# Rebuilding the first sequence's pass of an adaLN transformer block: banks, rope sums, gates and input loads

### Which function is being tuned?

```python
mod = (_silu(L0_c) @ L0_wmod).reshape(8, 6, 1, -1)
sa, ca, ga, sb, cb, gb = (mod[:, i] for i in range(6))
ga = (2 * (ga >= 0) - 1) * jnp.maximum(jnp.abs(ga), 0.25)
gb = (2 * (gb >= 0) - 1) * jnp.maximum(jnp.abs(gb), 0.25)
h = _layernorm(x) * (1 + ca) + sa
# attention on h: kv_latent = h @ w_kv_down; k_c, v_c from it; q_c = h @ w_q_down @ w_q_up
# k_r, q_r = rope(h @ w_k_rope), rope(h @ w_q_rope), the same for every head
# scores = [q_c, q_r] . [k_c, k_r] / sqrt(32); softmax; out = (attn @ v_c) @ w_out
x = x + ga * attention(h)
h = _layernorm(x) * (1 + cb) + sb
# up_gate = h @ W1.T; up_lin = h @ W3.T; hidden = fwht(silu(up_gate) * up_lin); out = hidden @ W2.T
x = x + gb * ffn(h)
```

### What does the change do?

In the stacks the content rows start at partition 48 in place of 64, so the 16 unused rows are gone, and so are their clears. In the first pass each task has a PSUM bank of its own list, the rope sums are made by VectorE, half of the rope staging copies are issued by ScalarE, and half of the first stack's rope copy is made by ScalarE. The raw gates come before the max tiles and the later modulation among them; two gate intermediates are written to PSUM. The weights' waits are split by weight. Sequences 2 to 7 were loaded in the first pass; now sequence 2 is loaded there and one more at the end of each later pass.

```diff
-    CONTENT_AT = P // 2
+    CONTENT_AT = 3 * HD
...
+        ROPE_PARTS = ((r_hi, r_hi), (r_hi, r_lo), (r_lo, r_hi))
+        FIRST_BANKS = {
+            "hT0": (SCB, []), "hT1": (SCB + 1, []), "kvrope": (SCB + 2, []), "q0": (MISC, [(mod_sb, 2)]),
+            "k0": (SCB, [(h_ready, 1)]), "v0": (MISC, [(lo_done, 1)]), "q1": (SCB + 2, [(kv_lo_done, 1), (rope_mul, 2)]),
+            "k1": (PVB, [(w_hi_done, 3), (wq_lo_done, 1)]), "v1": (SCB, [(lo_done, 2)]), "maxT0": (MISC, [(v_evac, 1)]),
+        }
...
+            def bank(self, name):
+                return FIRST_BANKS[name][0] if self.kinds == FIRST else MISC
...
+            def load_x(b):
+                wait(sp, x_rest, 16 * (b - 2))
+                sp.dma_start(x[:, b, :, :], x_in[b].rearrange("(t p) d -> p t d", p=P)).then_inc(x_rest, 16)
...
-                    stage_rope(k.b + 1)
+                    stage_rope(k.b + 1, (0, 1) if k.cur else (0,))
                     load_stack(k.b + 1, 0, k.cur)
-                if k.kinds == FIRST:
-                    sp.wait_ge(mod_psum, 2)
-                    load_ones(NG - 1)
...
-                if not k.cur:
+                if k.kinds == FIRST:
                     sp.wait_ge(gate_sb, 1)
                     sp.dma_start(gates_dram, gate_row).then_inc(gates_sent, 16)
-                    for b in range(2, B):
-                        sp.dma_start(x[:, b, :, :], x_in[b].rearrange("(t p) d -> p t d", p=P)).then_inc(x_rest, 16)
+                    sp.wait_ge(mod_psum, 2)
+                    load_ones(NG - 1)
+                    load_x(2)
                     sp.wait_ge(w_lo_done, 1)
-                    sp.dma_start(hada[:, :], hada_in).then_inc(x_rest, 16)
+                    sp.dma_start(hada[:, :], hada_in).then_inc(hada_sb, 16)
                     sp.wait_ge(gates_sent, 16)
+                elif k.b + 3 < B:
+                    load_x(k.b + 3)
...
# TensorE, first pass
-                    if k.kinds == FIRST and s == 0:
-                        pe.wait_ge(mod_sb, 2)
                     if k.kinds == FIRST and s == 3:
+                        pe.wait_ge(w_hi_done, 1)
+                        pe.wait_ge(w_lo_done, 1)
+                    if k.kinds == FIRST and s == 4:
+                        pe.wait_ge(wq_lo_done, 1)
+                    if k.kinds == FIRST and s == 5:
                         pe.wait_ge(w_hi_done, 2)
                         pe.wait_ge(w_lo_done, 2)
-                    if k.kinds == FIRST and s == 4:
-                        pe.wait_ge(wq_lo_done, 1)
                     if k.kinds == FIRST and s == 6:
+                        raw_gates()
+                    if k.kinds == FIRST and s == 10:
+                        pe.wait_ge(gate_sb, 1)
+                    if k.kinds == FIRST and s == 12:
                         later_modulation()
-                    if k.kinds == FIRST and s == 5:
-                        raw_gates()
...
+                        if k.kinds == FIRST and (mg, qt, j) == (0, 0, J // 2):
+                            pe.wait_ge(rope_half, 1)
...
# ScalarE, first pass
+                    if k.kinds == FIRST and s == 5:
+                        act.wait_ge(rlo_done, 1)
+                        for part, sources in enumerate(ROPE_PARTS):
+                            nc.scalar.dma_start(rope_rows[HD * part:HD * (part + 1), 1, :].bitcast(f32),
+                                                sources[1][HD:2 * HD, :].bitcast(f32)).then_inc(rope_staged, 16)
+                    if k.kinds == FIRST and s == 10:
+                        act.wait_ge(rope_staged, STAGED)
+                        nc.scalar.copy(stack[0][0:3 * HD, J // 2:J, :, :],
+                                       rope_rows.bitcast(f32).rearrange("p (o a) s -> p o a s", o=1)
+                                       .to_broadcast([3 * HD, J // 2, 2, S])).then_inc(rope_half, 1)
...
# VectorE
-                gate_in = ps[0:B, SCB + 1, :]
-                nc.vector.tensor_scalar(gate_sign, gate_in, 0.0, 2.0, ALU.is_ge, ALU.mult).then_inc(gate_step, 1)
+                gate_in, gate_tmp = ps[0:B, SCB + 1, :], ps[0:B, MAXB + 2, :]
+                nc.vector.tensor_scalar(gate_tmp, gate_in, 0.0, 2.0, ALU.is_ge, ALU.mult).then_inc(gate_step, 1)
                 dve.wait_ge(gate_step, 1)
-                nc.vector.tensor_scalar(gate_sign, gate_sign, -1.0, None, ALU.add).then_inc(gate_step, 1)
+                nc.vector.tensor_scalar(gate_sign, gate_tmp, -1.0, None, ALU.add).then_inc(gate_step, 1)
                 dve.wait_ge(gate_step, 2)
-                nc.vector.tensor_tensor(gate_row, gate_in, gate_sign, ALU.mult).then_inc(gate_step, 1)
+                nc.vector.tensor_tensor(gate_tmp, gate_in, gate_sign, ALU.mult).then_inc(gate_step, 1)
                 dve.wait_ge(gate_step, 3)
-                nc.vector.scalar_tensor_tensor(out=gate_row, in0=gate_row, scalar=0.25, in1=gate_sign,
+                nc.vector.scalar_tensor_tensor(out=gate_row, in0=gate_tmp, scalar=0.25, in1=gate_sign,
                                                op0=ALU.max, op1=ALU.mult).then_inc(gate_sb, 1)
...
+                    nc.vector.tensor_tensor(rope_s[:, :], ps[LAT + PART:P, bank, :], trig[LAT + PART:P, :], ALU.mult).then_inc(rope_mul, 1)
                     wait(dve, kv_hi_done, k.b + 2)
                     nc.vector.tensor_tensor(kv[LAT:P, :], ps[0:LAT, bank, :], kv[0:LAT, :].bitcast(f32), ALU.subtract).then_inc(kv_lo_done, 1)
-                    nc.vector.tensor_tensor(rope_s[:, :], ps[LAT + PART:P, bank, :], trig[LAT + PART:P, :], ALU.mult).then_inc(rope_mul, 1)
+                    if k.kinds == FIRST:
+                        turned = rope_c[0:PART, :]
+                        dve.wait_ge(rope_mul, 2)
+                        nc.vector.tensor_tensor(r_hi[:, :], turned, rope_s[:, :], ALU.add).then_inc(rhi_done, 1)
+                        dve.wait_ge(rhi_done, 1)
+                        nc.vector.tensor_tensor(turned, turned, rope_s[:, :], ALU.add).then_inc(rope_added, 1)
+                        dve.wait_ge(rope_added, 1)
+                        nc.vector.tensor_tensor(r_lo[:, :], turned, r_hi[:, :].bitcast(f32), ALU.subtract).then_inc(rlo_done, 1)
...
# GpSimd
-            def clear_hole(g):
-                nc.gpsimd.memset(stack[g][0:CONTENT_AT, :, :, :].bitcast(f32), 0.0).then_inc(holes_clear, 1)
...
-            for g in range(NG - 1):
-                clear_hole(g)
-            deviation(0)
-            for i, (lo, raw, hi) in enumerate(((wkr_lo, wkr_raw, wkr_hi), (wb_lo, wb_raw[:, :], wb_hi))):
+            def weights_lo(i, lo, raw, hi):
                 pool.wait_ge(w_hi_done, i + 1)
                 nc.gpsimd.tensor_tensor(flat(lo[:, :, :]), raw, flat(hi[:, :, :]).bitcast(f32), ALU.subtract).then_inc(w_lo_done, 1)
+            weights_lo(0, wkr_lo, wkr_raw, wkr_hi)
+            deviation(0)
...
                 h_lo_parts(k.b + 1)
...
-                if k.nxt:
+                if k.kinds == FIRST:
+                    weights_lo(1, wb_lo, wb_raw[:, :], wb_hi)
+                if k.cur and k.nxt:
                     wait(pool, rope_staged, STAGED * (k.b + 1))
...
                 if k.kinds == FIRST:
-                    pool.wait_ge(mod_psum, 2)
-                    clear_hole(NG - 1)
-                    for g in range(2):
-                        copy_rope(0, g, False)
+                    copy_rope(0, 0, False, J // 2)
+                    copy_rope(0, 1, False)
                     pool.wait_ge(ones_set, 16 * NG)
```

More of the change, by code:

```diff
@@ L140, in adaln_block @@
             ("hid_lo", [P, HT, S], f32r))
-        first_in_sb, wmod_a, wmod_b, w_in, trig_in_sb = (sem(n) for n in ("first_in_sb", "wmod_a", "wmod_b", "w_in", "trig_in_sb"))
-        x_first, x_second, x_rest = sem("x_first"), sem("x_second"), sem("x_rest")
+        first_in_sb, wmod_a, wmod_b, wq_in_sb, wb_in_sb, trig_in_sb = (
+            sem(n) for n in ("first_in_sb", "wmod_a", "wmod_b", "wq_in_sb", "wb_in_sb", "trig_in_sb"))
+        x_first, x_second, x_rest, hada_sb = (sem(n) for n in ("x_first", "x_second", "x_rest", "hada_sb"))
         silu_c = sem("silu_c")
@@ L148, in adaln_block @@
         gate_psum, gate_step, gate_sb, gates_sent = (sem(n) for n in ("gate_psum", "gate_step", "gate_sb", "gates_sent"))
-        consts, ones_set, holes_clear = sem("consts"), sem("ones_set"), sem("holes_clear")
+        consts, ones_set = sem("consts"), sem("ones_set")
         stats_done, aggr_done, eps_added, rstd_done = (sem(n) for n in ("stats_done", "aggr_done", "eps_added", "rstd_done"))
@@ L162, in adaln_block @@
         rope_copied = [sem(f"rope_copied{g}") for g in range(NG)]
+        rope_half = sem("rope_half")
         hi_done, lo_done = sem("hi_done"), sem("lo_done")
@@ L307, in _ @@
             sp.dma_start(wmod_sb[:, :, 0:2 * D], wmod_rows[:, :, 0:2 * D]).then_inc(wmod_a, 16)
-            sp.dma_start(wq_raw[:, :], wq_in).then_inc(w_in, 16)
-            sp.dma_start(wb_raw[:, :], wb_in).then_inc(w_in, 16)
```

(51 more changed lines are left out.)

### Where does the old version spend its time?

The page is one execution under the profiler, slowest core; times in us unless marked ns, Lnnn a source line. Parts: engine busy times, 40 slices in busy tenths (PEclk is TensorE's granted clock), DMA queues, the critical chain, the costliest instruction groups (busy, mean ns, idle before and its releaser), DMA issues.

```text
span 855.7 us, 12423 instructions
## 1 busy us (share of the span) xinstructions
PE 811.5 (95%) x4324; PEld 549.2 (64%) x4324; DVE 524.8 (61%) x923; ACT 457.0 (53%) x853; POOL 406.2 (47%) x306
## 2 busy tenths in 40 slices
PE   2778999999999999999999999999999999999997
PEld 2435555565565565565555554457898988989887
DVE  2476777877867777777777767477334343343332
ACT  1205677767767767767767767664133242242321
POOL 7573555465466366366366474137414234133211
PEclk9957999999999999999999999999999999999999
DMA  5295364464454554544644647200001001001010
GB/s 176 37 157 116 54 98 59 80 83 64 77 78 63 83 72 66 88 66 70 87 62 71 89 58 148 91 20 20 31 1 31 30 1 31 0 31 31 0 32 25
DMA packets 40529, 52.99 MB, mean 62 GB/s; under 512 B 12360, under 2 KB 23880, under 8 KB 40480
## 3 DMA queue, kind: packets, MB, share of 16 engines
q1 hardware_dynamic: 40224, 52.11, 35.6%
q10 hardware_dynamic: 256, 0.26, 0.2%
HBM read 16.39 MB, written 4.47 MB: 24 GB/s over the span
## 4 chain that ended last, share of the span: by engine, by line
PE 80%; DMA 7%; ACT 6%; DVE 3%; POOL 2%; issue 2%; SPq 0%; ACTq 0%; POOLq 0%; DVEq 0%
PE ps L478 30%; PE ps L590 13%; PE ps L504 12%; PE ps L582 11%; PE ps L650 11%; DMA stack<-neg_max 6%; ACT probs L714 3%; PE ps L484 1%; POOL stack L1032 1%; PE ps L541 1%; ACT h_hi L673 1%; DMA w_raw<-w2t 1%; ACT h_raw L668 1%; ACT neg_max L745 1%; ACT pv_sb L678 1%
## 5 line engine op out<-in xcount | busy, mean ns | idle before, releaser
L916 DVE TENSOR_REDUCE maxima<-ps 128x1 f32<-128x512 f32 x512 | 320.0, 682 | 101.6 <-PE ps L582 99.4
L714 ACT ACTIVATE probs<-ps 128x512 f32<-128x512 f32 x512 | 273.0, 608 | 122.0 <-PE ps L590 121.8
L590 PE MATMUL ps<-stack 113*128 113x512 f32 x512 | 217.4, 428 | 9.9 <-DMA stack<-neg_max 8.6
L582 PE MATMUL ps<-stack 112*128 112x512 f32 x512 | 208.9, 415 | 1.3 <-DVE maxima L916 1.3
L590 PEld LDWEIGHTS ps<-stack 113*128 113x128 f32 x512 | 96.7, 190 | 142.1 <-ACT probs L714 68.4
L504 PE MATMUL ps<-probs,v_ones 128*32 128x512 f32 x1024 | 136.4, 605 | 0.0
L764 ACT ACTIVATE silu_sb<-ps 128x512 f32<-128x512 f32 x64 | 38.3, 598 | 164.0 <-PE ps L478 164.0
L1041 POOL CAST stack<-rope_rows 48x4096 fp32r<-48x4096 f32 x32 | 115.7, 3619 | 13.2 <-DMA rope_rows<-r_hi 9.6
L582 PEld LDWEIGHTS ps<-stack 112*128 112x128 f32 x512 | 99.9, 196 | 24.2 <-DVE maxima L916 7.4
L957 DVE TENSOR_TENSOR hid<-ps,silu_sb 128x512 f32<-128x512 f32 x64 | 44.2, 690 | 93.3 <-PE ps L478 86.7
L1012 POOL TENSOR_TENSOR h_lo<-h_raw,h_hi 128x512 fp32r<-128x512 f32 x32 | 40.9, 1288 | 95.7 <-ACT h_hi L673 95.4
(11 more groups left out here) (109 smaller groups left out, 1028.5 us busy)
## 6 DMA issues: line engine op xcount, KB each, us to landing
stack<-parts SPq DMA_DIRECT2D x96, 256.0 KB, 7.5
x<-x_in SPq DMA_DIRECT2D x8, 512.0 KB, 10.7
attn<-pv_sb SPq DMA_DIRECT2D x32, 128.0 KB
inv<-inv_dram SPq DMA_DIRECT2D x16, 256.0 KB
out<-x SPq DMA_DIRECT2D x7, 512.0 KB, 3.1
gate_now<-gates_dram SPq DMA_DIRECT2D x16, 128.0 KB, 4.3
wmod_sb<-wmod SPq DMA_DIRECT2D x1, 1024.0 KB, 10.0
rope_rows<-r_hi SPq DMA_DIRECT2D x32, 32.0 KB, 2.0
```

The source lines that it names most:

```text
L582: nc.tensor.matmul(ps[:, MAXB + max_turn[at], :], stack[mg][0:MROW, j, 0, qt * P:(qt + 1) * P], stack[mg][0:MROW, j, 1, :], start=True, st ...
L590: nc.tensor.matmul(ps[:, SCB + sc_turn[at], :], stack[g][0:MROW + 1, j, 1, kt * P:(kt + 1) * P], stack[g][0:MROW + 1, j, 0, :], start=True ...
L714: nc.scalar.activation(probs[:, s % 2, j, :], ps[:, SCB + sc_turn[J * s + j], :], ACT.Exp, scale=SCALE).then_inc(exp_done, 1)
L916: nc.vector.tensor_reduce(out=maxima[mg % 2][:, qt, j:j + 1], in_=ps[:, MAXB + max_turn[at], :], axis=AX.X, op=ALU.max).then_inc(max_free, 1)
```

### How fast was the old version?

| | before |
|---|---|
| median of 3 runs | 860.49 us (860.36 to 860.83) |
| the profiled execution: time, span | 857.46 us, 855.7 us |
| busy over the span: PE, DVE, ACT, POOL | 95%, 61%, 53%, 47% |
| busy between 110 and 210 us: PE, DVE | 98.89 us, 76.10 us of 100 |
| busy between 40 and 70 us: PE, DVE | 20.2 us, 23.0 us of 30 |
| granted TensorE clock, 40 to 70 us | 0.50 |
| granted TensorE clock, 110 to 510 us | 1.00 |

### What happened to the run time?

Change in run time: -1.1%.

| | before | changed |
|---|---|---|
| median of 7 runs each | 860.49 us (858.30 to 862.63) | 849.73 us (849.56 to 855.07) |
| ratio, 95% interval | 1 | 0.9891 [0.9868, 0.9913] |
| the recorded execution: time, span | 857.46 us, 855.7 us | 849.67 us, 847.9 us |
| first max tile (PE) | 48.38 us | 35.84 us |
| first score tile (PE) | 69.94 us | 58.20 us |

The kernel is 1.1% faster. The last three lines of the table are the reading to hold on to: the first score tile starts 11.74 us earlier, and 3.9 us of that (789.7 - 785.8) are lost behind it.

The account below looks back on a forecast made before the run. TensorE was taken as the bound, with only the first score tile's start able to move: 11 - 2 + 2.5, about 12 us earlier, so 860.5 - 12 = 848.5 us, 8 in 10 between 844 and 853.

Parts of the forecast that it names:

- the narrower stacks: Score matmuls: fewer stack rows shorten the contraction, not the columns that stream, so no gain was given.
- The front chain: Before the first max tile: without the clears rstd ends near 8.7 us and kvrope starts near 18, about 6 us earlier.
- The later modulation: Among the max tiles: moved there, it gives some 2 us back.
- The write itself: First neg_max write, 5.89 us before: with one input being loaded it takes 2 to 4, 2 to 3 us less.
- The gates: Before the first max tile: gate steps of 2.93 and 3.25 us take 0.7 each through PSUM, 5 us less.
- all of it ahead of the PE-bound part: From first score tile to end: the 12 us gained before it carry over whole, 860.5 to 848.5 us.
- The other side: Later passes: five input loads each stretch a neg_max write by 4 us, 20 against 12, giving 868 us; slower 0.04.

Follow-up runs that it names:

- the two parts: The kernel before with the clears gone and the inputs of sequences 3 to 7 loaded one in each later pass; 857.66 us, ratio 0.9961.

### Why was the prediction right, and which step of it was wrong?

The main cause, as shown: three clears on GpSimd, 10.4 us together, stood ahead of the layer norm's rstd (the reciprocal of its standard deviation), and everything up to the first score tile hung on rstd. Put back into the changed kernel, they move its first score tile from 59.3 to 64.2 us and the time from 851.1 to 856.7 us, which is no longer measurably faster than before (0.9979, interval up to 1.0003). Taken out alone, they bring the median of the kernel before from 858.9 to 851.2 us. With the gate steps in PSUM as well it is 850.6 us, with a recorded first score tile 7.6 us earlier than before; the whole change took 849.7 and 851.1 us. All that is gained lies ahead of the first score tile, the first matmul that makes attention scores.

**The time: 848.5 us forecast, 849.73 us measured, inside the range.** That it came so close is in part luck: in the two recorded executions the gain is 7.8 us and not the 12 that were forecast, and only because the kernel before ran 3 us longer in its median than in its record is the difference of the medians 10.8 us (8.4 us when both were measured again). The mechanism and the place were right: TensorE's matmul work after the first score tile did not change, and the narrower stacks gave nothing (a score matmul's mean is 428 ns with 113 rows and 429 ns with 97).

**The front chain, right in size.** rstd was forecast to end near 8.7 us and ended at 8.10; kvrope near 18, measured 16.79; the rope sums near 25, measured 22.80; the first max tile from 48.38 to about 37, measured 35.84 and 36.92 us in two records. A term that was not in the sum helped: the four normalising steps that follow rstd took 3.80 us on VectorE while GpSimd was splitting weights, and take 1.38 us alone.

**The later modulation, mis-sized.** 2 us were given back for moving it among the max tiles; it takes 3.42 us on PE, and the stretch from the first max tile to the first write of the negated maxima is 2.7 us longer (18.35 against 15.64 us). The write itself was forecast 2 to 3 us shorter and is 1.93 us shorter (3.96 against 5.89). 12.54 - 2.71 + 1.93 makes the 11.7 us at the first score tile; the forecast said 11.5 to 12.

**The gates, right in size on VectorE and wrong in what they are worth.** The forecast counted 5 us less on VectorE as 5 us less before the first max tile: 6 from kvrope's earlier start and 5 from the gates made its 11. The four steps take 2.7 us and took 7.5, and in the kernel before they were on the path: PE waited 5.37 us for a VectorE step behind them. But once they are short, the first stack's load is the next to be waited for. With the clears out and the gates in PSUM the first max tile came 2.7 us earlier than with the clears out and the gates meeting GpSimd (41.54 against 44.22 us, TensorE at the same slow pace ahead of it). The measured 12.5 us at the first max tile are 7.7 from kvrope and 4.9 behind it, so that the forecast's 11 were near it in part by luck. And in the changed kernel the gate steps are not on the path at all: with their intermediates back in SBUF two of them are 1.65 and 3.25 us long, and the first max tile still waits 8.8 us for the first stack's load. They count where the rest of the front is as before. With the clears out alone the same kernel took 847.7 us in one recorded execution and 859.8 in another: in the first the gate steps ended 0.2 us ahead of GpSimd's copies, in the second they ran beside them, 3.45 and 3.25 us long, and the first score tile stood at 70.1 and not at 60.0 us. They came late in the second because TensorE's products ahead of them ran at half the pace (1.19 against 0.70 us for the first two of kvrope). With the gates in PSUM the slow pace alone left the first score tile at 62.3 us: 7.8 of the 10.1 us were the meeting, and the gates in PSUM take it away.

**The step that failed: "all of it ahead of the PE-bound part".** The forecast carried the 12 us at the first score tile to the end one to one. From that tile to the end the recorded execution needs 789.7 us and needed 785.8. 2.5 us of the 3.9 are a new wait: the load of sequence 3, which the change puts at the end of the first pass with scores, is issued 2.8 us ahead of a write of the negated maxima, the small transfer that score tiles wait for; the write takes 6.87 us, and PE stands still for 2.44 us. With all inputs loaded in the first pass again and the rest of the change kept, that wait is 0.39 us and the stretch 785.3 us. 1.5 us more went where the granted clock read 0.91 and 0.92 in the feed-forward part (1.00 before). The changed kernel's second record keeps the wait (2.71 us) at 790.0 us for the stretch, with the clock at 1.00 all through the feed-forward part; in that record another 0.8 us went at a write two passes later. The wait is thus in both records, the clock's share only in one.

**The other side.** The forecast's way to a slower kernel was this collision in each of five passes, 4 us each. It is real, and in the first record it comes once: in the next pass the input load is issued at 176.15 us and the write at 180.73, 4.6 us later, and PE does not wait (in the second record one of these later writes made PE wait 0.6 us). Together with the clears out alone, the later loads seem to lose: 857.7 us against 851.2, with a wait of 2.62 us at the same place and a granted clock of 0.50 behind it.

Inside the changed kernel with the inputs loaded together it is 853.2 us against 851.1 and 849.7; the intervals overlap, but the first score tile is clearly later. So the two pieces suit each other: with one input in the first pass the fourth stack's load goes out at 49.5 to 50.5 us, more than 4 us ahead of the write; with all six SP issues inputs until 53.5 us, that load goes out at 55.1 us, just ahead of the write, and the first score tile stands at 64.9 us.

What stays open: banks of their own, rope sums on VectorE and shared copies were not taken out one by one. In the records they go with a first score tile 3 us earlier (59.3 us against 62.3 with the clears out and the gates in PSUM alone), somewhat less than the 4 us that the later loads give back. And the medians differ by 10.8 us where the two records differ by 7.8: the kernel before ran between 855.2 and 863.8 us in all batches, its record is of an execution of 857.46, and what its longer executions do was not recorded. Nor is it known why TensorE's pace around kvrope differs between executions.

### What carries over to other kernels?

Look at what an engine with slack does before the first link of a chain, not only at the engine that is busy: initialising memory on GpSimd ahead of a tiny step cost some 5 to 6 us of the time here. An earlier start is only kept if nothing that moved with it meets a small latency-bound transfer later: place bulk loads by what they are queued ahead of. And where one kernel's executions differ by 1%, record a short and a long one before a cause is named; here two engines missed each other by 0.2 us in the short one and met in the long one, because a third engine had fallen behind.

### What did the runs show of the hardware?

Two VectorE steps that read and write SBUF, a tensor_scalar and a scalar_tensor_tensor of 8x512, stood still beside a GpSimd instruction, while the same steps with an operand in PSUM did not: 0.41 and 0.68 us alone, 3.45 and 3.25 us beside copies of about 3.6 us, 0.68 us each beside the same copies with one operand in PSUM. Each of the long ones ends a few tenths after a copy ends (the two copies span 32.95 to 40.28 us; the steps end at 36.82 and 40.81), so they waited for the whole instruction. Not every VectorE step on SBUF does: the layer norm's statistics took 1.38 us for four steps beside a copy in the kernel before, and 1.39 us with no copy beside them. The Trainium skill, page "SBUF — State Buffer", section "Who interferes with whom", states it as an exclusive lock on a port pair that the two engines share, held for the whole instruction, with the other one blocked; the trace agrees for the two gate steps, with the numbers just given.

In these records a small write landed about when the bulk transfers that were issued ahead of it from another engine's queue were through. The 8 KB write of the negated maxima, issued by ScalarE, landed at 121.86 us, when the 512 KB input load issued 2.8 us ahead of it by SyncE (9.4 us to landing) was through at about 121.6; behind a stack load issued 0.6 us ahead, with the inputs before it, it took 10.21 us, behind one issued 4.7 us ahead, with a single input before it, 3.96 us. The Trainium skill, page "DMA: Bandwidth & Descriptors", section "Queues, rings and completion order", says that a transfer's semaphore increment lands only after every earlier write of that DMA engine, across its queues; the landings here agree with it, though no run showed the data and the increment apart.

The first two matmuls of kvrope took 0.70 us together in two records and 1.19 us in the others, and in two records of one kernel, with 0.70 and with 1.19, the granted clock of the stretch read 1.00 in both, although the products took nearly twice as long in one. Why is open. TensorE's waits of 2.3 to 2.7 us at the start of the second pass of scores were followed by a granted clock of 0.50 in the record with the two parts and of 0.54 in that with the gates back, and by 1.00 in both records of the changed kernel.
